# Routing steps placed anew in an attention and expert pipeline; the last value product gets its own PSUM bank

### What does this kernel compute?

```python
attn = softmax(einsum('bnc,bmc->bnm', q, k) + rel_bias) * scale
h = h + layernorm(einsum('bnm,bmc->bnc', attn, v) @ proj_w + proj_b)      # h1
xf = layernorm(h).reshape(-1, 64)                                           # n3
probs = softmax(xf @ gate_w + gate_b)                                       # 8 experts
top2_vals, top2_idx = top_k(probs, 2)
cw = zeros.at[rows, top2_idx].add(top2_vals)
for e in range(8):
    out += cw[:, e] * (gelu(xf @ W1[e] + b1[e]) @ W2[e] + b2[e])
h = h + out
```

### What does the change do?

The tables are written anew. Batch 0 has all 28 DVE parts by slot 20 (before: by slot 22) and its PE steps by slot 21.5 (before: 23). Batch 1 has its parts 0 to 13 and its first three PE steps inside the attention loop, the rest at `x(0)` to `x(7)` (before: parts from 9 on and all PE steps in the expert loop). Batches 2 and 3 move by some steps. The value products of the last group write bank 4 rather than 6 and no longer wait for the copy of the group before; the fold of that group waits for it instead. The copies of the last two groups on ACT and DVE are issued at other places, and on PE the last value products stand ahead of the wait for the last scores.

```diff
-        PE_POST = by_slot((16, 18, 20, 22.5, 23), x(0, 1, 3, 7, 8), x(10, 11, 14, 21, 22), x(24, 25, 29, 36, 37))
-        ACT_POST = by_slot((17, 19, 21, 23, 23), x(1, 2, 4, 8, 9), x(11, 12, 16, 22, 23), x(25, 26, 31, 37, 38))
-        DVE_POST = by_slot((9,) * 3 + (13,) * 5 + (15, 17, 19) + (21,) * 8 + (22,) * 9,
-                           (15,) * 3 + (19,) * 5 + (21,) + x(0, 1) + x(3) * 3 + x(4) * 5 + x(5) * 5 + x(6) * 4,
-                           (21,) * 3 + x(2) * 5 + x(7, 11, 13) + x(15) * 3 + x(17) * 5 + x(18) * 5 + x(19) * 4,
-                           x(3) * 3 + x(12) * 5 + x(17, 26, 27) + x(30) * 3 + x(32) * 5 + x(33) * 5 + x(34) * 4)
-        POOL_POST = by_slot((9, 14), (15, 20), (21,) + x(2), x(3, 13))
+        PE_POST = by_slot((14, 15.5, 17.5, 20.5, 21.5), (19.5, 22, 22.5) + x(5, 7), x(7, 11, 15, 22, 24), x(18, 27, 31, 39, 41))
+        ACT_POST = by_slot((14, 16, 18, 21, 22), (20, 22, 23) + x(6, 8), x(8, 12, 17, 23, 25), x(19, 28, 33, 40, 42))
+        DVE_POST = by_slot((9,) * 3 + (11,) * 5 + (13, 15, 17) + (18,) * 4 + (19,) * 6 + (20,) * 7,
+                           (15,) * 3 + (17,) * 5 + (19, 20, 22) + (23,) * 3 + x(0) * 5 + x(1) * 5 + x(3) * 4,
+                           (22,) * 3 + x(2) * 5 + x(4, 9, 13) + x(16) * 3 + x(17) * 5 + x(18) * 5 + x(19) * 4,
+                           x(5) * 3 + x(12) * 5 + x(15, 20, 29) + x(32) * 3 + x(33) * 5 + x(35) * 5 + x(36) * 4)
+        POOL_POST = by_slot((9, 12), (15, 18), (22,) + x(2), x(5, 13))
...
# DVE
             weight_sums(NG - 1)
-            attention_out(NG - 2)
...
-            attention_out(NG - 1)
             for k in range(KC + LAG + 2):
+                if k == 1:
+                    attention_out(NG - 2)
+                if k == 4:
+                    attention_out(NG - 1)
...
# ACT
-                nc.scalar.activation(oT[:, :], ps[:, 6, 0:GT * P], ACT.Copy).then_inc(oT_ev, 1)
+                nc.scalar.activation(oT[:, :], ps[:, 4 if g == NG - 1 else 6, 0:GT * P], ACT.Copy).then_inc(oT_ev, 1)
...
                 probs_out(n)
+                if n == B * NT - 1:
+                    sums_out(NG - 2)
...
-            sums_out(NG - 2)
-            sums_out(NG - 1)
             for k in range(KC):
+                if k == 1:
+                    sums_out(NG - 1)
...
# PE
             def values(g, *pairs):
                 b = g // 2
                 pe.wait_ge(pT_ev, 2 * GT * (g + 1))
-                at_least(pe, o_read, g)
+                bank = 4 if g == NG - 1 else 6
+                if bank == 6:
+                    at_least(pe, o_read, g)
...
             def values_rows(g):
                 pe.wait_ge(oT_ev, g + 1)
                 if g == 0:
                     pe.wait_ge(fold_set, 1)
+                if g == NG - 1:
+                    pe.wait_ge(o_read, g)
...
+            values(NG - 1, 0, 1, 2)
+            values_rows(NG - 2)
             pe.wait_ge(s_max, B * NT)
-            values_rows(NG - 2)
-            values(NG - 1, 0, 1, 2)
             for k in range(KC + LAG + 2):
...
-                if k == 1:
+                if k == 3:
                     values_rows(NG - 1)
```

More of the change, by code:

```diff
@@ L1175, in values @@
                 pe.wait_ge(pT_ev, 2 * GT * (g + 1))
-                at_least(pe, o_read, g)
+                bank = 4 if g == NG - 1 else 6
+                if bank == 6:
+                    at_least(pe, o_read, g)
                 for m in (2 * p + side for p in pairs for side in range(2)):
                     side = C * (m % 2)
-                    ins = mm(ps[side:side + C, 6, 0:GT * P], vals[:, b, m, :],
+                    ins = mm(ps[side:side + C, bank, 0:GT * P], vals[:, b, m, :],
                              pT[:, g % 2, m, :, :].rearrange("p t n -> p (t n)"), start=(m < 2), stop=(m >= NT - 2))
```

### What does the profiler show before the change?

The page is one execution under the profiler, slowest core; times in us unless marked ns, Lnnn a source line. Parts: engine busy times, 40 slices in busy tenths (PEclk is TensorE's granted clock), DMA queues, the critical chain, the costliest instruction groups (busy, mean ns, idle before and its releaser), DMA issues.

```text
span 254.1 us, 3566 instructions
## 1 busy us (share of the span) xinstructions
PE 203.5 (80%) x1192; PEld 141.7 (56%) x1192; DVE 142.5 (56%) x396; ACT 131.9 (52%) x248; POOL 59.7 (23%) x84
## 2 busy tenths in 40 slices
PE   6846969984689778999989728965979689799982
PEld 5422339974689655776756513552645347466641
DVE  3669664568747543456777680069647435744440
ACT  2373752356225477778766612265628446755530
POOL 3000000228700000024260160017231212333341
PEclk9998899999558999999999955697779589999996
DMA  4150580000000000000000000900380019216701
GB/s 133 17 126 12 115 123 0 3 0 1 3 0 0 0 0 3 0 1 3 1 0 4 0 0 16 224 11 0 82 166 0 3 34 196 50 36 137 136 0 30
DMA packets 16899, 10.58 MB, mean 42 GB/s; under 512 B 11188, under 2 KB 16500, under 8 KB 16882
## 3 DMA queue, kind: packets, MB, share of 16 engines
q1 hardware_dynamic: 16402, 10.34, 20.0%
q10 hardware_dynamic: 480, 0.03, 0.1%
HBM read 9.51 MB, written 0.86 MB: 41 GB/s over the span
## 4 chain that ended last, share of the span: by engine, by line
PE 54%; DVE 26%; issue 8%; ACT 7%; POOL 2%; DMA 1%; POOLq 0%; SPq 0%; DVEq 0%; ACTq 0%
PE ps L976 17%; PE ps L1251 8%; PE ps L1179 6%; PE ps L1168 6%; DVE ts L327 5%; PE ps L1219 2%; PE ps L1259 2%; PE ps L1072 2%; DVE n L625 2%; ACT pT L924 2%; DVE n L710 2%; PE ps L1075 2%; ACT ts L835 2%; PE ps L1189 2%; PE ps L1020 2%
## 5 line engine op out<-in xcount | busy, mean ns | idle before, releaser
L966 ACT ACTIVATE ts<-ps,b1s 128x378 f32<-128x378 f32 x64 | 33.4, 576 | 23.6 <-PE ps L976 23.5
L657 DVE CUSTOM_DVE_ANT_0 ts<-ps,hankel 126x742 f32<-126x742 f32 x24 | 22.2, 930 | 23.4 <-PE ps L976 23.3
L916 ACT ACTIVATE xT<-ts,nmax 126x742 f32<-126x742 f32 x24 | 22.0, 915 | 17.9 <-DVE nmax L657 17.8
L1251 PE MATMUL ps<-ts,w2s 128*64 128x378 f32 x128 | 27.9, 558 | 0.5 <-DVE kbuf L784 0.5
L976 PE MATMUL ps<-hS,w_h 128*128 128x378 f32 x64 | 26.4, 412 | 0.5 <-ACT ts L966 0.5
L1168 PE MATMUL ps<-ident,xT 126*126 126x126 f32 x144 | 20.3, 277 | 6.6 <-ACT pT L924 5.8
L1168 PEld LDWEIGHTS ps<-ident,xT 126*126 126x126 f32 x144 | 15.4, 141 | 14.7 <-ACT xT L916 10.1
L976 PE MATMUL ps<-kS,qk 128*126 128x372 f32 x96 | 22.0, 352 | 0.8 <-DVE vals L599 0.8
L976 PE MATMUL ps<-hS,w_l 128*128 128x378 f32 x64 | 22.5, 352 | 0.0
L1179 PE MATMUL ps<-pT,vals 126*64 126x378 f32 x96 | 21.8, 571 | 0.7 <-DVE qbuf L673 0.5
L924 ACT ACTIVATE pT<-ps 126x378 f32<-126x378 f32 x48 | 20.3, 474 | 0.8 <-PE ps L1168 0.8
(11 more groups left out here) (175 smaller groups left out, 403.6 us busy)
## 6 DMA issues: line engine op xcount, KB each, us to landing
gb<-gate_rows SPq DMA_DIRECT2D x8, 378.0 KB, 6.2
qk<-gate_rows SPq DMA_DIRECT2D x8, 378.0 KB, 6.3
xT<-in_x_columns SPq DMA_DIRECT2D x2, 375.0 KB, 3.5
hankel<-table_ext SPq DMA_DIRECT2D x1, 675.3 KB
xr<-in_x SPq DMA_DIRECT2D x4, 157.5 KB
out<-h SPq DMA_DIRECT2D x4, 157.5 KB
w1s<-in_L_ffn_W SPq DMA_DIRECT2D x2, 256.0 KB
w2s<-in_L_ffn_W SPq DMA_DIRECT2D x1, 256.0 KB
```

The source lines that it names most:

```text
L657: nc.vector.tensor_tensor_reduce(out=sc[:, i % 2, :].rearrange("p (h m) -> p h m", h=2), in0=s, in1=bias, scale=-1.0, scalar=BIG, op0=ALU. ...
L916: nc.scalar.activation(pr[:, i % 2, 0:NW], sc[:, i % 2, :], ACT.Exp, bias=nmax[:, i % 2:i % 2 + 1], scale=-1.0, accum_out=rsum[:, i:i + 1] ...
L966: nc.scalar.activation(ge[:, k % RG, :], ps[:, k % 4, 0:HALF], ACT.Gelu, bias=b1s[:, k % E:k % E + 1]).then_inc(gelu_done, 1)
L1251: mm(ps[side:side + C, 4 + k // 2 % 2, 0:HALF], w2s[:, k % E, :], ge[:, k % RG, :], start=True, stop=True).then_inc(down_mm, 1)
```

### How fast was the old version?

| | before |
|---|---|
| median of 3 runs | 253.75 us (253.53 to 254.94) |
| the profiled execution | 255.92 us, span 254.1 us |
| granted PE clock, mean | 0.889 |
| PE busy | 203.5 us (80%) |
| DVE busy | 142.5 us (56%) |
| ACT busy | 131.9 us (52%) |
| Pool busy | 59.7 us (23%) |

### What happened to the run time?

The edit saved 6.8% of the run time.

The changed kernel takes 237.76 us (median of 4 runs, 234.72 to 242.82) against 253.75; the ratio is 0.9321 with a 95% interval of 0.9228 to 0.9414, so 16 us less. Some executions of every kernel ran at a lower granted clock throughout, here the one of 242.82 us, and ratios are formed without them. The profiled execution took 234.72 us, span 233.0, against a span of 254.1 before.

A forecast was written before the change was run, and what follows sets the result against it. TensorE was taken to set the pace in the attention loop, with PE full from 222 us on. 253.75 less 11 (earlier first expert product), less 3 (expert loop), plus 1 (worse placements) gave about 240.7 us, range 234.5 to 248.

The forecast's parts named there:

- The attention loop 2 to 4 us longer: Attention loop: added DVE parts of batches 0 and 1 would lengthen it by 2 to 4 us.
- Pool's chain: Attention loop: Pool's routing chain of about 4 us has two slots instead of four for batch 0, partly lengthening the loop.
- The other reason: Attention loop: DVE's 13.2 us idle for the scores would take in over half of about 4.5 plus 4 us added.
- The first expert product near 152 us, 11 us sooner: End of attention loop: without PE's stall and low clock, the first expert product starts near 152 instead of 163.3 us.
- The tail of about 8 us: Behind the last scores: 24 value products at full clock, twelve transposes, the fold and batch 0's weights, about 8 us on PE.
- Expert loop 3 us shorter: Expert loop: batch 1's gate product and Exp leave; two table loads go, PE's 5.2 us routing waits shrink, about 3 us.
- Two table loads less: Expert loop: batch 1's Exp leaves it, so two table loads of 1.28 us go, part of the 3 us.
- Later batches only move by one or two steps, nothing gained, 1 us lost: Expert loop: later batches' steps move only one or two slots; 1 us is added for placements that fit worse.
- Nothing gained in the last half of the expert loop: Expert loop from 222 us on: PE is full and nothing is gained.
- The way to the other side: Slots 17 to 23: DVE's in-order posts hold back scores, PE idles, stall merely moves plus 4 us: 258 us; slower 0.05.

### Why the prediction came out as it did

The forecast was 240.7 us in a range of 234.5 to 248; 237.76 was measured. The total holds, in part by luck: the first expert product came 7.0 us sooner where 11 was forecast, and the time behind it was 14.1 us shorter where 2 was forecast, so that one miss took back some of the other. By these two traces the gain is 21.1 us and by the medians 16.0, where 13 was forecast.

The main cause of the measured gain is that PE no longer waits for batch 0's routing weights at the end of the attention loop. Its new slots take PE's stall there from 4.87 to 0.61 us and let the last value products run at the full clock (twenty in 3.40 us, where eight had taken 2.79 behind the stall). Put into a kernel that has only the new bank, they took it from 252.2 to 239.3 us; between the two traces 7.5 us of that lie behind the first score minimum, and the other 5.5 in a head that was shorter with the same instructions, for which no cause is shown. The second piece is of the same kind: in the first 32 expert steps PE, in its fixed order, stands less for the routing of batches 1 and 2 (28.7 to 19.5 us for the first 16, and 23.3 to 18.6 for the next).

The parts in the order in which they were added, new bank, batch 0's rows, batch 1's, batches 2 and 3. From the first score minimum on, by one trace each, they give 5.7, 7.5, 1.9 and 3.3 us (169.0, 163.3, 155.8, 153.9, 150.6). By the medians of the whole kernel they give 2.0, 12.9, -3.3 and 4.8 (254.21, 252.22, 239.29, 242.58, and 237.76 in another round). Both ways make batch 0's rows the largest piece. The bank's 5.7 is too much: taken alone out of the changed kernel it cost about 3. The sign of batch 1's piece is open.

**The attention loop 2 to 4 us longer: nearly.** It went from 57.1 to 61.7 us, 4.6 longer. Batch 0's rows alone made it 60.0, batch 1's 61.7. Pool's chain, which was given as one reason, is in the trace: DVE waits 1.9 us for it with batch 0's rows and 3.2 us in two waits with batch 1's as well. The other reason, that DVE's idle time would take in over half of the added parts, did not hold: DVE was busy 4.2 us more in the loop (33.0 and 37.3 us; 8.5 were counted, with a part 8 of batch 1 that was in the loop already) and idle as long as before (24.1 and 24.4).

**The first expert product near 152 us, 11 us sooner: too much.** It came at 156.29, 7.0 sooner, and 2.7 of these are the shorter head. The tail of about 8 us was right as long as only batch 0 moved: 7.8 us were measured then. With batch 1's rows it was 10.5, since its second transposes and its gate products then stand in the same tail and PE waits for the copies of ACT and DVE between them. In the changed kernel it was 12.2: the clock also fell behind the gate products, and the last twenty value products took 5.09 us instead of 3.40, which is the whole difference of 1.7. The prediction had counted batch 1's parts as DVE load and left out that PE has to stand for them in the order of issue.

**Expert loop 3 us shorter: this is the step that failed.** It was shorter by 13.9 us over its first 32 steps. The term took two table loads and part of a wait of 5.2 us for the gate weights, and left out that PE stands for the whole of batch 1's routing there: two groups of transposes, twelve gate products and then DVE's chain up to the weights. With the new bank and that routing in the expert loop the first 16 steps take 26.7 to 27.0 us, in three traces; with it moved they take 19.5 to 19.6 in three and 21.9 in a fourth, an execution of 245.61 us. The difference lies ahead of the first transposes of batch 1's weights, which come 12.0 us behind the first expert product with the new bank alone and 4.6 us with batch 1's routing moved; the steps behind them take 15.0 and 15.0. Between these two traces PE's busy time in the 16 steps falls from 20.0 to 15.3 us (2.4 of the 4.7 are the 18 matmuls that moved ahead of them, the rest goes with the clock, 0.87 and 1.00) and its idle time by 2.7.

The low clock in these steps is not the cause of their length. With batch 0's rows but not batch 1's, the clock fell inside the twelve gate products, behind a wait of 1.41 us and others of under 1 us, and stayed low for about 7 us; PE was busy 2.2 us longer than with the bank alone (22.2 against 20.0) and the steps took 26.7 us against 26.9, for PE only waited less for DVE's weights (0.41 against 2.89 us). Where PE has to work through, the clock does cost: the eight value products behind the stall of 4.73 us took 2.79 us against 1.49. The Trainium skill, "TensorE: Matmul & The Clock Gate", section "What's actually happening", has the two rates, 1.2 and 2.4 GHz, with the half rate after idle time; the trace agrees, with eight products at 2.79 us after 4.73 us of idle time against 1.49.

**Two table loads less: right, and small.** ACT has 246 instructions instead of 248, and a load takes 1.28 us. The Trainium skill, "ScalarE: Activation LUTs", section "What ACT_TABLE_LOAD costs", gives about 1283 ns for the load and about 1380 more for a drain; the trace agrees with the first figure. The second does not show here: in the kernel before, the Exp ended 0.03 us ahead of a load and the next Gelu began 0.01 us behind it.

```profile
171.35 0.24 ACT L942 ACTIVATE pt<-pt 126x48 f32<-126x48 f32 x1 [1.17 <-DVE pt L728]
171.62 1.28 ACT L966 ACT_TABLE_LOAD   x1
172.91 1.51 ACT L966 ACTIVATE ts<-ps,b1s 128x378 f32<-128x378 f32 x3
```

**Later batches only move by one or two steps, nothing gained, 1 us lost: wrong.** The rows of batches 2 and 3 took steps 16 to 31 from 23.4 to 18.6 us. The handover was 1.7 us longer with them, which is the clock behind the gate products and not shown to be their doing, and steps 32 to 47 took 0.4 more; 3.3 are left with the smaller changes. The windows of steps 16 to 31, in the changed kernel and in the one with all new tables but the old bank, and PE's longest wait in them with the old rows of batches 2 and 3, show where it went:

```profile
175.80:194.40 18.60, 17.71 (x102) 12.18 (x102) 10.63 (x29) 12.62 (x23) 5.43 (x6) 0.92 0.28 63
185.20:203.80 18.60, 16.59 (x103) 11.09 (x102) 10.68 (x30) 12.76 (x23) 5.42 (x6) 1.00 0.29 62
...
186.20 0.82 PE L1236 MATMUL ps<-ident,cws 126*72 126x126 f32 x3 [2.60 <-DVE cws L767]
```

PE is busy 17.71 of 18.6 us, at 0.92, where it was busy 19.33 of 23.4 at 0.85: idle time down from 4.1 to 0.9 us, and busy time down by 1.6 for nearly the same matmuls. At 1.00 the steps took 18.6 us as well. The wait of 2.60 us for batch 2's weights is gone; the longest in its place is 0.89 us. Which of the moved steps of these two batches did it was not tried alone.

**Nothing gained in the last half of the expert loop: right.** From step 32 to the end the kernels take 38.8 and 38.6 us.

**The way to the other side**, a stall merely moved into slots 17 to 23, came true in part: 4.6 us of loop and the slower tail. It did not reach its 258 us, since the loop stayed at the full clock (1.00 in every stretch of 10 us from 80 to 150 us).

### What carries over to other kernels?

Price a stall of TensorE twice, by the idle time and by the work behind it at the low clock (here 4.73 us, then eight products at 2.79 instead of 1.49), but count the second only where TensorE sets the time: in the expert steps 2.2 us more of busy time changed nothing, as it would have waited for VectorE anyway. In a fixed order of issue look for the steps that PE meets before another engine has them ready, and put their producers earlier on the other engines. Each part put in costs something there, even where that engine has idle time (here 4.6 us of loop for 23 us behind it, by the two traces). To judge such a change cut both traces at the same events, compare their totals with the medians, and don't read a difference of 3 us between medians before the part ahead of the change has been compared.

### What did the runs show of the hardware?

The clock fell without a long idle stretch. At the twelve gate products of batch 1, which stand behind waits of 0.6 to 1.5 us, it fell within them or within 2 us behind them in four of the eight traces and stayed at the full level there in the other four. The kernel with batch 0's rows alone did the one and, in its second trace, the other. What decides it is not shown.

The head, whose instructions are the same in all kernels, took 81.4 to 87.0 us, and in one and the same kernel 81.4 in one execution and 85.2 in another. A part of it arises at the first products of the program. The first four query products with batch 0's rows, and with batch 1's as well:

```profile
5.52 2.36 PE L997 MATMUL ps<-xT,wq 128*128 128x378 f32 x4 [0.27 <-DMA wk<-in_L_tok_W_key]
...
5.85 2.89 PE L997 MATMUL ps<-xT,wq 128*128 128x378 f32 x4 [0.60 <-DMA wk<-in_L_tok_W_key]
```

The weights came 0.3 us later in the second, and its products ran at the low clock for longer (four such products take 1.43 us at the full clock); by the first product of `hS` with `wqk_h`, at 59.0 and 63.5 us, that kernel was 4.5 us behind. Both kernels repeated this in a second trace (58.9 and 62.8 us). What in them decides it stays open.

Another part is the clock's timing after one idle stretch. The timeline of PE in the kernel before, behind a wait of 3.88 us:

```profile
65.56 1.01 PE L1035 MATMUL ps<-wqk_h 128*128 128x256 f32 x3 [3.88 <-DVE vals L599]
66.37 1.46 PE L1089 MATMUL ps<-ident,n 126*128 126x126 f32 x6
67.48 0.66 PE L976 MATMUL ps<-hS,wqk_h 128*128 128x378 f32 x1
...
73.40 1.01 PE L1035 MATMUL ps<-wqk_h 128*128 128x256 f32 x3 [0.65 <-DVE vals L599]
```

and in the kernel with the new bank and batch 0's rows, behind a wait of 3.90 us:

```profile
65.75 1.01 PE L1048 MATMUL ps<-wqk_h 128*128 128x256 f32 x3 [3.90 <-DVE vals L608]
66.56 1.46 PE L1102 MATMUL ps<-ident,n 126*128 126x126 f32 x6
67.68 0.66 PE L989 MATMUL ps<-hS,wqk_h 128*128 128x378 f32 x1
...
71.64 0.62 PE L1048 MATMUL ps<-wqk_h 128*128 128x256 f32 x3 [0.65 <-DVE vals L608]
```

Both come out of the same wait 0.2 us apart and both begin slowly (three products 1.01 us). The second is back at the full clock before 71.64 (three products 0.62 us); the first is still low at 73.40. From 60 to 84 us the granted clock was 0.72 and 0.93. So the same idle stretch cost 1.9 us more in one execution than in the other (7.84 us from the first of these rows to the last, against 5.89). The second trace of the kernel with batch 0's rows, whose head took 85.2 us, needs 7.84 us here as well and is still low at 73.48: that is half of the 3.8 us between the two heads of this one kernel.
